# Transposing the second halves of the attention operands: one DMA of eight blocks, two visits wholly on TensorE, and another spread of useless products

### What does this kernel compute?

```python
z = x @ U                                   # U from the QR of P (144 x 64)
x = x + ((z @ expm(A(cond))) - z) @ U.T     # A: skew, 64 x 64, one for each sequence
...
mod = silu(c) @ ada_w + ada_b               # six vectors of 144 for each sequence
h = layer_norm(x) * (1 + sc_msa) + sh_msa
q, k, v = heads(h @ wq), heads(h @ wk), heads(h @ wv)    # 16 heads of 9
att = softmax(q @ k.T / 3)                  # 128 x 128 for each head
x = x + g_msa * (att @ v) @ wo
h = layer_norm(x) * (1 + sc_mlp) + sh_mlp
x = x + g_mlp * (gelu(h @ fc1) @ fc2)       # hidden 576
```

### What does the change do?

The four halves of q and k of a visit now lie side by side, so that blocks 0 to 3 are the first half of q's heads, 4 to 7 q's second half, 8 to 11 k's second half and 12 to 15 k's first half; the columns of the k weights are rolled by half on the host to give this order. From visit 2 on SyncE issues one transpose of blocks 12 to 15 and one of blocks 4 to 11. In visits 0 and 1 (`FILL`) TensorE turns all sixteen blocks: blocks 0 to 3 and 12 to 15 into bank 6, which VectorE copies out, and blocks 4 to 11 into bank 3, which ScalarE copies out. In the fill there are fewer useless products; among the pivots there are two more groups of three, six more follow the pivots, and the odd visits from 15 to 21 get three ahead of the turn of their maxima (`AWAKE_AT`).

```diff
--- before.py
+++ after.py
@@ -89,9 +89,11 @@
 
 UNPACK_AT = 7
 PRODUCTS_AFTER = ("poly", (1, 1))
-WARM_AT = range(54, 62)
+WARM_AT = range(54, 64)
 LEFT_BANKS = (6, 7, 5)
 LATE = 2
+FILL = 2
+AWAKE_AT = range(2 * B - 1, VISITS - 1, 2)
 
 
 def chunk(c):
@@ -228,11 +230,13 @@
         ssq, ny, my = sb("ssq", [T, 2, H]), sb("ny", [T, 2, H]), sb("my", [T, 2, H])
         gain, hy = sb("gain", [T, 2, H]), sb("hy", [T, 2, H])
         res = [sb(f"res{h}", [T, 2, H, HD]) for h in range(2)]
-        parts = [[brief[:, 2 * k + h, :].bitcast(BF16).rearrange("p (h d) -> p h d", h=H) for h in range(2)] for k in range(2)]
+        parts = [[brief[:, 2 * h + k, :].bitcast(BF16).rearrange("p (h d) -> p h d", h=H) for h in range(2)] for k in range(2)]
 
         n_qkT, n_hid = H // 4 * T, FFC * 2 * T
-        qkT = [[skw_r[:, (2 * k + h) * n_qkT:(2 * k + h + 1) * n_qkT].bitcast(BF16)
-                .rearrange("p (n t) -> p n t", t=T) for h in range(2)] for k in range(2)]
+        both_parts = [brief[:, 2 * h:2 * h + 2, :].rearrange("p k n -> p (k n)").bitcast(BF16) for h in range(2)]
+        both_turned = [skw_r[:, 2 * h * n_qkT:(2 * h + 2) * n_qkT].bitcast(BF16).rearrange("p (n t) -> p n t", t=T)
+                       for h in range(2)]
+        qkT = [[both_turned[h][:, 8 * k:8 * k + 8, :] for h in range(2)] for k in range(2)]
         hid = skw_r[:, 4 * n_qkT:4 * n_qkT + n_hid].rearrange("p (c h t) -> p c h t", c=FFC, h=2)
         prob = [skw_t[:, g * 4 * T:(g + 1) * 4 * T].rearrange("p (i t) -> p i t", t=T) for g in range(4)]
         o_raw = [skw_t[:, (4 + h) * 4 * T:(5 + h) * 4 * T].rearrange("p (g t) -> p g t", t=T) for h in range(2)]
@@ -289,8 +293,9 @@
         ssq_ready, norm_ready = sem("ssq_ready"), sem("norm_ready")
         first_parts, parts_ready = sem("first_parts"), sem("parts_ready")
         qT_full, qT_ready = sem("qT_full"), sem("qT_ready")
+        rest_turned, rest_ready = sem("rest_turned"), sem("rest_ready")
         keys_turned = [sem(f"keys_turned{h}") for h in range(2)]
-        turned = [[sem(f"{n}_half_turned{h}") for n in "qk"] for h in range(2)]
+        turned = [sem(f"turned{h}") for h in range(2)]
         s_full, max_ready = sem("s_full"), sem("max_ready")
         nmp_ready, mT_full, nmT_ready = sem("nmp_ready"), sem("mT_full"), sem("nmT_ready")
         sT_full, prob_ready, prob_used = sem("sT_full"), sem("prob_ready"), sem("prob_used")
@@ -364,17 +369,12 @@
             for l in range(LAYERS):
                 load(gmod[:, l, :, :], spread_mods[:, l, :].partition_broadcast(T), f"gmod{l}")
 
-            def heads_of(k, h, a):
-                return parts[k][h][:, 8 * a:8 * a + 8, :].rearrange("p h d -> p (h d)")
-
-            for v in range(VISITS):
+            for v in range(FILL, VISITS):
                 h = v % 2
                 sp.wait_ge(parts_ready, v + 1)
-                if v >= 2:
-                    sp.wait_ge(sT_full, 4 * (v - 2) + 4)
-                sp.dma_start_transpose(qkT[1][h][:, 0:4, :], heads_of(1, h, 0)).then_inc(keys_turned[h], 16)
-                for k in range(2):
-                    sp.dma_start_transpose(qkT[k][h][:, 4:8, :], heads_of(k, h, 1)).then_inc(turned[h][k], 16)
+                sp.wait_ge(sT_full, 4 * (v - 2) + 4)
+                sp.dma_start_transpose(both_turned[h][:, 12:16, :], both_parts[h][:, 12 * T:16 * T]).then_inc(keys_turned[h], 16)
+                sp.dma_start_transpose(both_turned[h][:, 4:12, :], both_parts[h][:, 4 * T:12 * T]).then_inc(turned[h], 16)
 
             for pair in range(B // 2 - 1):
                 sp.wait_ge(mlp_added, STEPS - B // 2 + pair + 1)
@@ -776,12 +776,14 @@
 
                 h, l = v % 2, v // B
                 act.wait_ge(qkv_full, v + 1)
-                if v >= 2:
+                if FILL <= v < 2 * FILL:
+                    act.wait_ge(rest_turned, v - 1)
+                elif v >= 2:
                     if k == 0:
                         act.wait_ge(qT_full, v - 1)
                     else:
-                        act.wait_ge(keys_turned[h], 16 * (v // 2))
-                    act.wait_ge(turned[h][k], 16 * (v // 2))
+                        act.wait_ge(keys_turned[h], 16 * (v // 2 - 1))
+                    act.wait_ge(turned[h], 16 * (v // 2 - 1))
                 if l == 2:
                     act.wait_ge(qk_normed, 2 * (v - 2 * B) + k + 1)
                 src = qk[h][:, k, :, :] if l == 2 else \
@@ -789,6 +791,11 @@
                 src = src.rearrange("p h (o d) -> p h o d", o=1).broadcast_to([T, H, 3, HD])
                 dst = parts[k][h][:, :, 0:HROWS].rearrange("p h (s d) -> p h s d", d=HD)[:, :, (Q1, K1)[k], :]
                 a.activation(dst, src, ACT.Copy).then_inc(first_parts, 1)
+
+            def rest_out(v):
+                act.wait_ge(rest_turned, v + 1)
+                a.activation(both_turned[v % 2][:, 4:12, :].rearrange("p n t -> p (n t)"), ps[:, 3, :].bitcast(BF16),
+                             ACT.Copy).then_inc(rest_ready, 1)
 
             def exps(v, g):
                 act.wait_ge(sT_full, 4 * v + g + 1)
@@ -893,6 +900,7 @@
                     visit_at(o_out, slot - 1)
                     visit_at(first, slot + 1, 0, start=1)
                     visit_at(first, slot + 1, 1, start=1)
+                    visit_at(rest_out, slot)
                     pair_at(to_gelu, slot, 4)
                     visit_at(exps, slot - 1, 1)
                     visit_at(exps, slot - 1, 2)
@@ -1204,6 +1213,8 @@
             for r in both_halves:
                 i = mm(ps[r, 7, 0:C], linvT[r, :], pT2[r, :])
             i.then_inc(uT_full, 1)
+            for r in range(6):
+                mm(ps[:, 3, :], identb[:], sel[:, 4 * (r % 4):4 * (r % 4) + 4, :])
             for n in range(2):
                 pe.wait_ge(zT_ready, n + 1)
                 pe.wait_ge(rmi_ready, n + 1)
@@ -1249,7 +1260,7 @@
                 pe.wait_ge(ln_ready, v + 1)
                 pe.transpose(o[:, 0:T], ln[0][v % 2][:, 0:128], ident[:])
                 if v == 0:
-                    stay_warm(6)
+                    stay_warm(3)
                 pe.wait_ge(tailp_ready, v + 1)
                 turn_parts(o.bitcast(BF16)[0:KS, 2 * T:3 * T], tailp[0][v % 2]).then_inc(hT_full, 1)
 
@@ -1265,7 +1276,7 @@
 
             def qkv(v):
                 if v == 1:
-                    stay_warm(6)
+                    stay_warm(2)
                 h, l = v % 2, v // B
                 o = refill(1, qkv_read, v + 1)
                 pe.wait_ge(hT_ready, v + 1)
@@ -1304,10 +1315,19 @@
                     stay_warm(2)
                 o = refill(6, qT_ready, v + 1).bitcast(BF16)
                 pe.wait_ge(parts_ready, v + 1)
-                for pair in range(H // 4):
-                    i = pe.transpose(o[:, pair * T:(pair + 1) * T],
-                                     parts[0][v % 2][:, 2 * pair:2 * pair + 2, :].rearrange("p h d -> p (h d)"), identb[:])
+
+                def pairs_turned(into, first_pair, n):
+                    for p_ in range(n):
+                        i = pe.transpose(into[:, p_ * T:(p_ + 1) * T],
+                                         both_parts[v % 2][:, (first_pair + p_) * T:(first_pair + p_ + 1) * T], identb[:])
+                    return i
+
+                i = pairs_turned(o, 0, 4)
+                if v < FILL:
+                    i = pairs_turned(o[:, 4 * T:8 * T], 12, 4)
                 i.then_inc(qT_full, 1)
+                if v < FILL:
+                    pairs_turned(refill(3, rest_ready, v + 1).bitcast(BF16), 4, 8).then_inc(rest_turned, 1)
 
             def last_turn(v):
                 o = refill(LAST_BANKS[v % 2][0], last_mod, v - LAST + 1)
@@ -1350,7 +1370,7 @@
             def operands(v, g, i):
                 hd = head_of(g, i)
                 r = 64 * (hd % 2)
-                return hd, [qkT[k][v % 2][r:r + HROWS, hd // 2, :] for k in (0, 1)]
+                return hd, [qkT[k][v % 2][r:r + HROWS, (hd + H // 2 * k) % H // 2, :] for k in (0, 1)]
 
             def maximum(v, hd):
                 r = slice(64 * (hd % 2), 64 * (hd % 2) + 64)
@@ -1358,15 +1378,17 @@
 
             def scores(v, g):
                 if v == 0:
-                    stay_warm(8)
+                    stay_warm(5 - 2 * g)
                 if v == 1:
                     stay_warm(1 + g)
                 if g == 0:
                     pe.wait_ge(qT_ready, v + 1)
-                    pe.wait_ge(keys_turned[v % 2], 16 * (v // 2 + 1))
-                else:
-                    for k in range(2):
-                        pe.wait_ge(turned[v % 2][k], 16 * (v // 2 + 1))
+                if v < FILL and g > 0:
+                    pe.wait_ge(rest_ready, v + 1)
+                if v >= FILL and g == 0:
+                    pe.wait_ge(keys_turned[v % 2], 16 * (v // 2))
+                if v >= FILL and g > 0:
+                    pe.wait_ge(turned[v % 2], 16 * (v // 2))
                 banks = [refill(6 + gg % 2, max_ready, 4 * v + gg + 1) for gg in (g, g + 1)]
```

(17 more changed lines are left out.)

### Where does the old version spend its time?

How to read it: one execution, slowest core, us unless ns; L and a number is a source line. 1 busy time by engine, 2 the same in 40 slices (tenths; PEclk the granted TensorE clock), 3 DMA queues, 4 the chain that set the end, 5 groups by cost and what they waited for, 6 DMA issues and landing times.

```text
span 364.7 us, 10730 instructions
## 1 busy us (share of the span) xinstructions
PE 304.6 (84%) x3474; PEld 211.6 (58%) x3478; DVE 293.6 (80%) x1511; ACT 207.4 (57%) x460; POOL 166.1 (46%) x536
## 2 busy tenths in 40 slices
PE   1969964981748888799999999999898989989896
PEld 0924821570125355477878777777666666766675
DVE  4999999999994678878888888797989887887632
ACT  4146110252002355788888888887786876768552
POOL 5424332457543322535454645444746555462442
PEclk9999565898678999999999999999999998999999
DMA  4697300049200223241222222222120223222101
GB/s 145 190 247 233 123 1 0 4 86 308 89 1 0 47 44 74 44 59 36 58 44 45 47 47 46 45 45 46 29 44 18 47 45 45 43 32 45 34 18 34
DMA packets 49503, 23.58 MB, mean 65 GB/s; under 512 B 40954, under 2 KB 47966, under 8 KB 49320
## 3 DMA queue, kind: packets, MB, share of 16 engines
q1 hardware_dynamic: 49448, 22.89, 27.1%
HBM read 12.82 MB, written 0.62 MB: 37 GB/s over the span
## 4 chain that ended last, share of the span: by engine, by line
PE 43%; DVE 36%; issue 8%; DMA 4%; POOL 3%; SPq 3%; ACT 1%; POOLq 0%; DVEq 0%
PE ps L1017 36%; DVE grow L1643 4%; DVE nmax L1972 3%; DVE top L1698 3%; DVE trow L1643 3%; DMA skw_r<-brief 3%; PE ps L1411 3%; DVE beta L1677 2%; DVE den L1683 2%; DVE tfac L1691 2%; DVE late L1665 2%; DMA tmask<-in_tmask 2%; DVE lead L1665 1%; PE ps L1308 1%; DVE skw_r L2021 1%
## 5 line engine op out<-in xcount | busy, mean ns | idle before, releaser
L1972 DVE TENSOR_REDUCE nmax<-ps 128x4 f32<-128x512 f32 x96 | 63.4, 684 | 12.2 <-PE ps L1017 12.0
L797 ACT ACTIVATE skw_t<-ps 128x512 f32<-128x512 f32 x96 | 52.0, 595 | 15.3 <-PE ps L1017 14.7
L449 POOL TENSOR_TENSOR root<-grow,half 32x1 f32<-32x1 f32 x64 | 34.6, 542 | 53.6 <-DVE grow L1643 53.2
L1017 PE MATMUL ps<-skw_r 54*128 54x128 bf16 x768 | 43.6, 218 | 5.4 <-issue 2.0
L1017 PEld LDWEIGHTS ps<-skw_r 54*128 54x128 bf16 x768 | 30.8, 94 | 21.1 <-issue 16.1
L1017 PE MATMUL ps<-mT_t,fc1w_t 128*128 128x256 f32 (+1 forms) x130 | 36.0, 379 | 0.0
L1017 PE MATMUL ps<-fc2w,skw_r 128*128 128x144 f32 (+1 forms) x240 | 34.7, 292 | 0.0
L1017 PEld LDWEIGHTS ps<-fc2w,skw_r 128*128 128x128 f32 (+1 forms) x240 | 30.8, 190 | 1.6 <-issue 0.2
L1017 PE MATMUL ps<-sel,identb 128*128 128x512 bf16 x63 | 18.8, 423 | 12.0 <-DVE grow L1643 10.9
L1017 PE MATMUL ps<-nmT,sel 64*128 64x128 bf16 x384 | 28.0, 218 | 0.0
L814 ACT ACT_TABLE_LOAD x21 | 26.9, 1283 | 0.4
(11 more groups left out here) (273 smaller groups left out, 817.8 us busy)
## 6 DMA issues: line engine op xcount, KB each, us to landing
gmod<-spread_mods SPq DMA_DIRECT2D x3, 1408.0 KB, 13.2
adaw_t<-in_ada SPq DMA_DIRECT2D x3, 432.0 KB
tails<-in_tail SPq DMA_DIRECT2D x3, 427.1 KB
skw_r<-brief SPq DMA_TRANSPOSE x72, 2.5
skw_t<-in_skw SPq DMA_DIRECT2D x1, 1024.0 KB
fc1w_t<-in_fc SPq DMA_DIRECT2D x3, 320.0 KB
fc2w<-in_fc SPq DMA_DIRECT2D x3, 288.0 KB
qkvw_t<-in_qkv SPq DMA_DIRECT2D x3, 216.0 KB
```

The costliest lines, as they stand in the source:

```text
L449: g.tensor_tensor(root[:, p, j:j + 1], grow[:, i % 4, 0:1], half[:], ALU.pow).then_inc(root_ready, 1)
L797: a.activation(prob[g].rearrange("p i t -> p (i t)"), ps[:, 2 + g % 2, :], ACT.Exp, scale=SCALE).then_inc(prob_ready, 1)
L1017: return pe.matmul(o, lhsT, rhs, start=start, stop=stop, skip_group_check=True)
L1972: d.tensor_reduce(nmax[:, v % 2, first:first + 7:2], ps[:, 6 + g % 2, :].rearrange("p (i t) -> p i t", i=4), AX_X, ALU.max, negate=True).t ...
```

### How long did it take before?

| | before |
|---|---|
| median of 3 runs | 367.59 us (367.21 to 371.71) |
| the profiled execution's own time | 366.48 us |
| its span | 364.7 us |
| TensorE products (PE), share of the span | 84% |
| VectorE (DVE) | 80% |
| ScalarE (ACT) | 57% |
| GpSimd (POOL) | 46% |
| mean granted TensorE clock | 0.934 |
| DMA transposes | 72 |

### What was expected?

The prediction took a chain through one visit's turns, scores and maxima to bound the fill, and later TensorE itself. Its terms 2.6 + 1.3 + 0.6 = 4.5 us from 367.6 gave 363.0 us, range 359.0 to 366.5.

### What happened to the run time?

New time over old: 0.9871, so faster.

| | before | after |
|---|---|---|
| median, us | 369.41 (367.21 to 371.71, 6 runs) | 363.53 (362.99 to 363.73, 6 runs) |
| ratio to before | | 0.9871, interval 0.9834 to 0.9908 |
| span of the profiled execution, us | 364.7 | 361.7 |
| mean granted clock | 0.934 | 0.943 |
| DMA transposes | 72 | 44 |

The kernel is 1.3% faster, and its six runs lie within 0.8 us where those of before spread over 4.5 us. The profiled execution of the kernel before took 366.48 us, less than any of its six runs, and that of the kernel after 363.47 us: the two traces show 3.0 us, while the ratio stands for about 4.8.

A forecast was written before the change was run, and what follows sets the result against it.

The forecast's parts named there:

- terms for the fill: Fill, about 119 to 160 us: useless products 3.0 and wait 1.35 us gained, turns 1.1 and larger copy 0.42 lost; net about 2.6.
- one issue saved at one place in the fill: Later visits' transposes: one DMA issue of 1.27 us goes, on the chain at 144.8 us; 1.3 us counted once.
- steady state: Later visits, after the fill: TensorE, nearly always busy, hides the transfer, so no further gain was counted.
- 14 of them at 3.0 us: Fill: three plus seven useless products of visit 0 and four ahead of visit 1's weights go, 0.216 us each.
- The clock at the pivots: Pivots, 105 to 110 us, granted clock 0.50: keeping it up through the rotation's products should give about 0.6 us.
- The useless products added in layer three: Layer three: twelve products cost 2.6 us, perhaps half in idle time, against at most 1.7 us lost at half speed; counted nothing.
- The feared case: Eight-block DMA lands late, second scores wait about 0.6 us in 22 visits: near 376 us; slower by over 2% had chance 0.04.

### Why was the prediction right?

The forecast was 363.0 us, 4.5 us less than before, and 363.53 was measured, 1.3% or about 4.8 us less by ratio. The direction and the time held. That the sum came out is in good part luck, because terms that were too large and too small made up for each other. The forecast put all of its 4.5 us ahead of 160 us. Of the 3.0 us between the two traces 2.3 are there at visit 5 (about 154 us), and the rest comes in layer three, less what was given back on the way. What the ratio has beyond 3.0 us lies in executions of the kernel before that are slower than its profiled one. The forecast's terms for the fill (3.0 and 1.35 us gained, 1.1 and 0.42 lost) also add up to 2.8 us, not to the 2.6 that it took.

The largest single cause that the runs show is one DMA transpose fewer between the split of q and k and the scores. With only the blocks in the new order and two transposes of four blocks made one of eight, the kernel took 364.96 us against 368.37 (ratio 0.9910, interval 0.9881 to 0.9940): 0.9 of the 1.3%. It is not the only way to most of the gain. With that transpose split in two again and the rest of the change kept, the kernel took 365.19 us against 368.37 (ratio 0.9912, interval 0.9878 to 0.9946). So the eight-block DMA is worth 0.9% alone and about 0.4% on top of the rest, the latter within the intervals.

The forecast counted 1.3 us for it, one issue saved at one place in the fill, and took steady state to hide the rest. That was the mis-sized term: alone it measured 3.3 us, between 2.2 and 4.4 by its interval. Its trace led the kernel before by 1.4 us behind the fill, as forecast, by 0.35 us more at a place where TensorE had waited for a transpose, and by 1.5 us more where the kernel before ran at half speed and this one did not; that the DMA caused the last is not shown.

Steady state doesn't always hide a transpose. Of 144 that had a transfer of 16,384 bytes of instructions begin between 0.5 us before and 2.0 us after their issue, 137 landed 0.5 to 2.5 us late, and of 405 that overlapped no transfer of instructions none was late. From 150 us on TensorE's waits for transposes, with the stops that the profile puts down to nothing it shows ("issue", one of them traced to a late transpose), took 1.1 to 6.3 us in the six traces with three transposes a visit (3.6 on average) and 0 to 3.3 us in the eight with two (1.2 on average). But the trace of the kernel before is the one with 1.1 us, and that of the changed kernel has 2.9, so between these two executions this was no gain.

The fill was forecast at 2.6 us from useless products taken out and two visits turned on TensorE. Of the 2.16 us by which visit 1 came sooner, 0.85 had come from the clock before the fill, so 1.3 remain. The step that failed was to price useless products as if all were on the chain, 14 of them at 3.0 us: four ahead of visit 1's weights ran while TensorE would have waited for VectorE anyhow. With all the old counts put back visit 1 came 0.7 us later and visit 5 no later, and the kernel took 364.02 us, ratio 0.9915, the same within the intervals. TensorE's turns in place of the DMA gained only 0.14 us at visit 0's second scores, once the DMA was a single one. With the first two visits turned by DMA the clock fell behind them, visit 5 came 0.8 us later, and the kernel took 363.71 us, ratio 0.9903, again the same within the intervals.

The clock at the pivots was forecast at 0.6 us. It gave 0.85 at the place (the reciprocal root's first step at 112.89 us for 113.74), but no time confirms it: without these products the changed kernel took 362.79 us, ratio 0.9883, and they alone left the kernel before at 1.0010. Without them the trace was still 0.94 us behind at visit 7, and drew level only where the changed kernel lost 0.96 us, in part to a late transpose. With them alone such waits and stops rose from 1.1 to 6.3 us. So whether the clock's gain is worth anything at the end stays open.

The useless products added in layer three were counted as nothing. In the traces they are 1.0 us, as the stretch of 3.4 us at half speed near 303 us is gone. Without them in the changed kernel a stretch came back at 258.8 us and cost 1.6 us in that trace, and the kernel took 364.82 us, ratio 0.9937, with runs from 362.63 to 367.32. Their own cost was hidden: they run while TensorE waits for the maxima. But added alone to the kernel before they brought nothing (1.0012), and in that trace the waits and stops told of above came to 5.7 us, for 1.1 before.

The feared case, the eight-block DMA so late that each visit waits, didn't come: its fastest landing is 0.64 us longer, but with one issue less the last block is there 0.7 us sooner where nothing disturbs it.

Open: the parts don't add up. The eight-block DMA alone and all the rest without it are each worth 0.9%, together 1.3%, and why some executions of the kernel before take 371 us and others 365 isn't in any trace. With 48 useless products more among the pivots, and its three transposes as they were, the kernel before took 365.33 us, 0.6% less (ratio 0.9937); with 104 more it took 368.35 (1.0015). So placement in time alone moves as much as most single terms here, and that the 0.9% of the eight-block DMA holds some of it is not excluded.

### What carries over to other kernels?

- Price a DMA on a tight schedule by how many of its kind there are and what else may run beside it, not by one undisturbed landing; here one transfer less a visit was worth 0.9% alone, where its issue time at the one place counted came to 0.35%.
- A useless product is free where something else is waited for, and taking it out there gains nothing: look at what its successor waits for before counting it.
- Follow one landmark through all repetitions in both traces. It shows at which visit a gain was made and at which it was given back, which no total shows; and remember that adding or removing instructions shifts everything tied to their count, so a test that takes useless products out is not a test of the products alone.

### What did the runs show of the hardware?

- Transfers of instructions delay DMA transposes: 137 of 144 were late where one of 16,384 bytes began between 0.5 us before and 2.0 us after the issue, and 84 useless products put ahead of the visits, which shift these transfers, took the late ones of the changed kernel from 17 of 44 to 4, while 128, about one period of them, left 16. Where one began 1.0 to 2.0 us after a transpose was issued, the typical delay was 1.4 to 1.6 us. The DMA: Bandwidth & Descriptors page of the Trainium skill, section Queues, rings and completion order, has the DMA engines take turns between queues packet by packet; that would let a transpose wait behind such a transfer, and no run here looked inside the engines.
- In these profiles a late landing can be booked as "issue" in the waits: 0.45 us ahead of visit 8's products were, though they began 0.09 us after the landing.
- A stretch of TensorE at half speed in layer three lasted 3.4 us in the three traces that have one, and a trace with it fell behind one without it by 1.0 to 1.7 us at that visit.
